# Expert rows gathered by a sorted table of tokens instead of scattered into slots, narrow slots one wide slot earlier, and three GpSimd drains in the expert stage

## What was changed

The scatter into `slots` and the loads from it go. The normalized rows are written once, in token order, to a DRAM array `rows_d`, with one padding row behind them. VectorE and TensorE turn the slot positions into a table of tokens by slot row (`sorted_i`): 32 small matmuls of one-hot matrices in the middle of `up` of group 2, and some vector operations on either side. GpSimd gathers the 39 row tiles by that table with indirect transfers, 15 ahead of the expert stage and 24 inside it. The order of slots changes so that the narrow ones come after wide slots 2, 4, ..., 14 and the stage ends with a wide one. GpSimd has a drain after slots 5, 11 and 17. The counts for routing are summed earlier (`prefix`, inside `down` of group 0); the last store of the shared result moves to ScalarE's queue with a semaphore of its own, and the first slot no longer waits for it; the second slot's rows are transposed earlier.

```diff
+    CHOSEN = 2 * TILES
...
-        if w >= 3 and w % 2:
-            SEQ.append((False, (w - 3) // 2))
+        if w >= 2 and w % 2 == 0:
+            SEQ.append((False, w // 2 - 1))
...
+        sorted_i = sb("sorted_i", [P, NBLK], I32)
...
-        slots = nc.dram_tensor("slots", (NBLK * P, ROW), F32, kind="Internal").ap()
+
+        rows_d = nc.dram_tensor("rows_d", (B * S + 1, ROW), F32, kind="Internal").ap()
...
+        SORT_AT = 2 * NF + 4
...
-                sp.dma_start(slots.rearrange("(b p) n -> p b n", p=P), padrow[:, :].rearrange("p (a n) -> p a n", a=1)
-                             .broadcast_to([P, NBLK, ROW])).then_inc(s["padded"], 16)
+                sp.dma_start(rows_d[B * S:, :], padrow[0:1, :]).then_inc(s["padded"], 16)
...
+                sp.wait_ge(s["ln2"], TILES)
+                sp.wait_ge(s["gates"], 1)
+                sp.dma_start(rows_d[0:B * S, :].rearrange("(t p) n -> p t n", p=P), xrows[:, :, :]).then_inc(s["rows_out"], 16)
...
-                sp.wait_ge(s["scat"], 2 * TILES * 16)
-                for q in range(AHEAD):
-                    sp.dma_start(xs[:, q, :], slots[ROWS[q] * P:(ROWS[q] + 1) * P, :]).then_inc(xs_in[q], 16)
+
+                sp.wait_ge(s["hp"], G * NF)
+                load_w1(sp, 2)
 
                 sp.wait_ge(s["half"], G)
                 sp.wait_ge(s["p_hi_out"], 16 * NPIECES)
@@ -406,10 +423,8 @@
                 for part in range(NF // W2_PART):
                     load_expert(0, part)
 
-                sp.wait_ge(s["hp"], G * NF)
-                load_w1(sp, 2)
                 sp.wait_ge(s["yp"], G * GT)
-                store(3)
+                load_w1n(sp, 0)
...
+                def gather(q):
+                    nc.gpsimd.indirect_dma_start(
+                        out=xs[:, q % XU, :], out_offset=None, in_=rows_d,
+                        in_offset=bass.IndirectOffsetOnAxis(ap=sorted_i[:, ROWS[q]:ROWS[q] + 1].bitcast(U32), axis=0)).then_inc(xs_in[q % XU], 16)
+
+                pool.wait_ge(s["rows_out"], 16)
                 pool.wait_ge(s["padded"], 16)
-                for t in range(TILES):
-                    for c in range(2):
-                        nc.gpsimd.indirect_dma_start(
-                            out=slots, out_offset=bass.IndirectOffsetOnAxis(ap=place[:, c, t:t + 1].bitcast(U32), axis=0),
-                            in_=xrows[:, t, :], in_offset=None).then_inc(s["scat"], 16)
+                pool.wait_ge(s["sorted_s"], 1)
+                for q in range(XU):
+                    gather(q)
 
                 nc.gpsimd.memset(nop[:, :], 0.0).then_inc(s["nopped"], 1)
                 last_token = pool.to_reg(B * S - 1)
-                pool.wait_ge(s["outst"], 16 * G)
+                pool.wait_ge(s["outst"], 16 * (G - 1))
+                pool.wait_ge(s["outst_last"], 16)
                 for n in range(NS):
                     for q in range(TILE0[n], TILE0[n + 1]):
                         pool.wait_ge(s["yw_s"], q + 1)
@@ -581,8 +599,13 @@
                             out=out_f, out_offset=bass.IndirectOffsetOnAxis(ap=xs[:, q % XU, C:C + 1].bitcast(U32), axis=0),
                             in_=yw[:, q % YW, :], in_offset=None, bounds_check=last_token, oob_is_err=False,
                             compute_op=ALU.add).then_inc(s["added"], 16)
-                pool.wait_ge(s["added"], 16 * NBLK)
-
+                    if n % 6 == 5:
+
+                        nc.gpsimd.drain()
+
+                    for q in range(XU, NBLK):
+                        if SLOT_OF[q - XU] == n - 1:
+                            gather(q)
...
+                nc.vector.tensor_tensor(xrows[:, :, C + 1:C + 1 + NE], rt["eq"][:, :, :], rt["tmp"][:, :, :], ALU.add).then_inc(s["gates"], 1)
...
-                shared_sum(0)
                 dve.wait_ge(s["rpre"], 1)
...
                 link(nc.vector.tensor_tensor(R["jump"], R["jump"], R["first"], ALU.subtract))
+                shared_sum(0)
...
+                for i, (op, n) in enumerate(((ALU.arith_shift_right, 7), (ALU.bitwise_and, P - 1))):
+                    link(nc.vector.tensor_scalar(split_i[:, i, :], place[:, :], n, None, op))
+                link(nc.vector.tensor_copy(split_f[:, :, :], split_i[:, :, :]))
+                numbers = lambda n: blockno[:, 0:n].rearrange("p (a e) -> p a e", a=1).broadcast_to([P, CHOSEN, n])
+                link(nc.vector.tensor_tensor(at_block[:, :, :], over(split_f[:, 0, :], NBLK), numbers(NBLK), ALU.is_equal))
+                for c in range(2):
+                    q = slice(c * TILES, (c + 1) * TILES)
+                    for i in range(2):
+                        nc.vector.tensor_tensor(who[:, q, i * NBLK:(i + 1) * NBLK], at_block[:, q, :], over(tokens[:, i, :], NBLK), ALU.mult).then_inc(s["who_s"], 1)
+                nc.vector.tensor_tensor(lanes[:, :, :], over(split_f[:, 1, :], P), numbers(P), ALU.is_equal).then_inc(s["who_s"], 1)
+
+                def sort_out():
+                    dve.wait_ge(s["table_p"], 1)
+                    v = bank_m[:, 2 * TE:2 * TE + 2 * NBLK].rearrange("p (j b) -> p j b", j=2)
+                    link(nc.vector.tensor_scalar(table[:, :], v[:, 0, :], float(P), float(NOBODY), ALU.mult, ALU.add))
+                    link(nc.vector.tensor_tensor(table[:, :], table[:, :], v[:, 1, :], ALU.add))
+                    nc.vector.tensor_copy(sorted_i[:, :], table[:, :]).then_inc(s["sorted_s"], 1)
...
+                        if n == SORT_AT:
+                            sort_out()
...
                         if i == 0:
-
-                            dve.wait_ge(s["outst"], 16 * G)
+                            dve.wait_ge(s["outst"], 16 * (G - 1))
+                        if i == UNIT0[1]:
+                            dve.wait_ge(s["outst_last"], 16)
...
-                def load_rows(q):
-                    if q >= XU:
-                        act.wait_ge(s["added"], 16 * TILE0[SLOT_OF[q - XU] + 1])
-                    act.dma_start(xs[:, q % XU, :], slots[ROWS[q] * P:(ROWS[q] + 1) * P, :]).then_inc(xs_in[q % XU], 16)
...
+                        if n == 0 and u == 1:
+                            rows_t(1)
...
                 rows_t(0)
+                act.wait_ge(s["ysum"], G * GT)
+                act.dma_start(out_v[:, (G - 1) * GT:, :], xall[:, (G - 1) * GT:, :]).then_inc(s["outst_last"], 16)
                 silu(0)
                 next_loads(0)
-                rows_t(1)
...
-                    for q in range(TILE0[n] + AHEAD, min(TILE0[n + 1] + AHEAD, NBLK)):
-                        load_rows(q)
...
+                        if g == 0 and f == NF - 2:
+                            prefix()
...
+                def sort():
+                    pe.wait_ge(s["who_s"], 5)
+                    for i in range(CHOSEN):
+                        last = nc.tensor.matmul(bank_m[:, 2 * TE:2 * TE + 2 * NBLK], lanes[:, i, :], who[:, i, :], start=i == 0, stop=i == CHOSEN - 1)
+                    last.then_inc(s["table_p"], 1)
...
+                    if n == SORT_AT:
+                        sort()
...
-                    if n == NF + 1:
-                        prefix()
...
+                        if n == 0 and u == 0:
+                            rows_t(1)
...
                 expert_up(0)
-                rows_t(1)
```

More of the change, by code:

```diff
@@ L136, in xattn_moe_kernel @@
         onesb = sb("onesb", [P, P], BF16)
-        iotas = sb("iotas", [P, NE + TILES + NBLK], I32)
+        iotas = sb("iotas", [P, NE + TILES + P], I32)
         ones8 = sb("ones8", [P, NE], F32)
@@ L142, in xattn_moe_kernel @@
         STEPS = NF // W2_PART
-        AHEAD = 8
         NPIECES = NE * NF * C // CW
@@ L181, in xattn_moe_kernel @@
         am = ExitStack()
+        so = ExitStack()
+        lanes = sb("lanes", [P, CHOSEN, P], BF16, so)
+        at_block = sb("at_block", [P, CHOSEN, NBLK], F32, so)
+        who = sb("who", [P, CHOSEN, 2 * NBLK], BF16, so)
+        so.close()
         xs = sb("xs", [P, XU, ROW], F32, am)
@@ L191, in xattn_moe_kernel @@
         falling = sb("falling", [P, NE], F32, ro)
-        blockno = sb("blockno", [P, NBLK], F32, ro)
+        blockno = sb("blockno", [P, P], F32, ro)
         cnti = sb("cnti", [P, NE], I32, ro)
@@ L199, in xattn_moe_kernel @@
         ebf = sb("ebf", [P, NS], F32, ro)
-        place = sb("place", [P, 2, TILES], I32, ro)
+        place = sb("place", [P, CHOSEN], I32, ro)
+        split_i = sb("split_i", [P, 2, CHOSEN], I32, ro)
+        split_f = sb("split_f", [P, 2, CHOSEN], F32, ro)
+        tokens_i = sb("tokens_i", [P, 2, TILES], I32, ro)
+        tokens = sb("tokens", [P, 2, TILES], F32, ro)
+        table = sb("table", [P, NBLK], F32, ro)
         ro.close()
@@ L219, in xattn_moe_kernel @@
                    sc mx ex rc nrm tp pt pv a_hi a_lo wo_d x2 ln2 dv_st dv_ag dv_rs dv_ms dv_nb
-                   ztp z_hi z_lo lg2 l2_s lgt lgc xb2 ws1_in ws2_in ws1_hi ws1_lo ws2_hi ws2_lo hp silu h_hi h_lo_pool h_lo_dve yp half ysum outst
```

(52 more changed lines are left out.)

## The computation

```python
x = x + attention(layernorm(x), ctx, ctx, mask)
h = layernorm(x).reshape(2048, 256)
probs = softmax(h @ Wg)                        # 8 experts
vals, idx = top_k(probs, 2)
weights = vals / (sum(vals) + 1e-9)
hpre = einsum('th,ehf->tef', h, W1) + b1       # 256 -> 1024
y = einsum('tef,efh->teh', silu(hpre), W2) + b2
out = einsum('te,teh->th', cw, y)              # cw: the two weights of a token, else 0
shared = silu(h @ Ws1 + bs1) @ Ws2 + bs2
x = x + out + 0.1 * shared
```

## The kernel as it stood

| | before |
|---|---|
| median of 3 runs | 663.76 us (662.14 to 664.89) |
| the profiled execution's own time | 662.24 us |
| span of the profiled execution | 660.5 us |
| PE busy | 614.9 us (93%) |
| POOL busy | 306.8 us (46%) |
| ACT busy | 373.3 us (57%) |
| DVE busy | 350.9 us (53%) |
| DMA through GpSimd's software queue | 8.81 MB, 7,248 packets |
| mean granted TensorE clock | 0.97 |

### Profiler output for the unedited kernel

How to read it: one execution, slowest core, us unless ns; L and a number is a source line. 1 busy time by engine, 2 the same in 40 slices (tenths; PEclk the granted TensorE clock), 3 DMA queues, 4 the chain that set the end, 5 groups by cost and what they waited for, 6 DMA issues and landing times.

```text
span 660.5 us, 13266 instructions
## 1 busy us (share of the span) xinstructions
PE 614.9 (93%) x4679; PEld 544.2 (82%) x4679; DVE 350.9 (53%) x724; ACT 373.3 (57%) x1036; POOL 306.8 (46%) x340
## 2 busy tenths in 40 slices
PE   7999999999999999999985599899999999999992
PEld 6777787678767976789874488899999999999992
DVE  4676447752776266746943041755546464646440
ACT  4778428752785187563443063674848475667540
POOL 4975618861887288452577400043331414233223
PEclk9999999999999999999997599899999999999997
DMA  8891433445335524000074237898898989897141
GB/s 269 260 256 41 117 125 129 142 146 163 113 115 179 167 101 145 2 0 33 1 250 163 74 99 224 289 384 249 227 321 226 330 254 299 288 266 267 22 140 16
DMA packets 65804, 113.81 MB, mean 172 GB/s; under 512 B 8684, under 2 KB 39180, under 8 KB 63820
## 3 DMA queue, kind: packets, MB, share of 16 engines
q1 hardware_dynamic: 46716, 68.17, 33.6%
q10 hardware_dynamic: 11776, 35.99, 14.7%
q0 software_dynamic: 7248, 8.81, 6.7%
HBM read 80.24 MB, written 33.62 MB: 172 GB/s over the span
## 4 chain that ended last, share of the span: by engine, by line
PE 71%; ACT 9%; issue 7%; DVE 5%; POOL 5%; DMA 1%; ACTq 0%; DVEq 0%; POOLq 0%
ACT pr L1043 7%; PE bank_t L293 4%; PE bank_t L291 4%; PE bank_t L292 4%; PE bank_s L291 4%; PE bank_s L293 4%; PE bank_s L292 4%; PE bank_s L1529 4%; PE bank_q L291 4%; PE bank_q L293 4%; PE bank_q L292 4%; PE bank_m L291 3%; PE bank_m L292 3%; PE bank_m L293 3%; PE bank_k L291 3%
## 5 line engine op out<-in xcount | busy, mean ns | idle before, releaser
L1043 ACT ACTIVATE pr<-bank_s,nmax 128x120 f32<-128x120 f32 x256 | 88.4, 371 | 42.8 <-DVE nmax L651 42.5
L579 POOL TENSOR_TENSOR nop<-nop 128x1 f32<-128x1 f32 x39 | 16.8, 430 | 199.0 <-DVE yw L971 196.7
L475 POOL TENSOR_TENSOR pr<-pr,rsum 128x480 f32<-128x480 f32 x64 | 62.7, 988 | 62.6 <-DVE rsum L655 62.2
L955 DVE TENSOR_TENSOR hh_lo<-hbT,hh_hi 128x512 fp32r<-128x512 f32 x78 | 53.8, 692 | 70.4 <-ACT hh_hi L1168 61.3
L1165 ACT ACTIVATE hbT<-bank_s,b_col 128x256 f32<-128x256 f32 (+1 forms) x120 | 42.7, 421 | 72.4 <-issue 31.6
L580 POOL DMA_INDIRECT out_dram<-yw,xs x39 | 61.7, 1581 | 8.4 <-POOL nop L579 7.3
L1043 ACT ACTIVATION_READ_ACCUMULATOR pr<-bank_s,nmax 128x1 f32 x256 | 55.5, 217 | 0.0
L1131 ACT ACTIVATE xg<-bank_s,bias_t 128x512 f32<-128x512 f32 x32 | 22.0, 689 | 58.5 <-PE bank_s L293 53.6
L1168 ACT ACTIVATE hh_hi<-hbT 128x512 fp32r<-128x512 f32 x78 | 49.3, 632 | 2.5
L1022 ACT ACTIVATE qh<-bank_q,bias_t 128x512 f32<-128x512 f32 x32 | 22.6, 706 | 42.4 <-PE bank_q L293 42.4
L651 DVE TENSOR_REDUCE nmax<-bank_s 128x4 f32<-128x480 f32 x64 | 38.9, 650 | 7.4 <-PE bank_s L1300 6.6
(11 more groups left out here) (353 smaller groups left out, 2166.4 us busy)
## 6 DMA issues: line engine op xcount, KB each, us to landing
praw<-in_L_ffn_W SPq DMA_DIRECT2D x32, 256.0 KB, 2.9
w2s<-zg_hi SPq DMA_DIRECT2D x32, 256.0 KB, 3.5
w2s<-zg_lo SPq DMA_DIRECT2D x32, 256.0 KB, 3.8
aT_hi<-w2s SPq DMA_DIRECT2D x32, 256.0 KB
aT_lo<-w2s SPq DMA_DIRECT2D x32, 256.0 KB
w2n_hi<-w2s ACTq DMA_DIRECT2D x6, 1024.0 KB
w2n_lo<-w2s ACTq DMA_DIRECT2D x6, 1024.0 KB
slots<-padrow SPq DMA_DIRECT2D x1, 5167.5 KB, 22.9
```

The costliest lines, as they stand in the source:

```text
L475: nc.gpsimd.tensor_tensor(pt, pt, rsum[:, n % 2, h, :].rearrange("p (t a) -> p t a", a=1).broadcast_to([P, GT, SK]), ALU.mult).then_inc(s[ ...
L955: nc.vector.tensor_tensor(hh_lo[:, n % 2, u, :], hbT[:, i % 4, :], hh_hi[:, n % 2, u, :].bitcast(F32), ALU.subtract).then_inc(s["hh_lo_s"], 1)
L1043: last = nc.scalar.activation(pr[:, n % 2, h, t, :], bank_s[h][:, t * SK:(t + 1) * SK], ACT.Exp, bias=nmax[st], accum_out=ssum[st])
```

## On the chip

Run time went down by 4.3%.

| | before | after |
|---|---|---|
| median of 8 runs | 664.01 us (662.14 to 665.09) | 635.03 us (633.77 to 635.76) |
| ratio | | 0.9565, 95% interval 0.955 to 0.958 |
| span of the profiled execution | 660.5 us | 632.0 us |
| mean granted TensorE clock | 0.97 | 0.994 |
| GpSimd's software queue | 8.81 MB, 7,248 packets | 9.76 MB, 7,584 packets |

The change makes the kernel 29 us faster. With TensorE's timeline the two spans can be laid side by side; each row of this table ends where TensorE takes up the next step. The times are worked out from the start of each step's first matmul; the last two rows meet at the end of the last one.

What follows compares the result with a forecast made beforehand. TensorE, 93% busy, was taken to bound the kernel. From 663.8 us, 23 came off for the scatters' pauses and 3 for the last-store wait, and 3.5 was added for routing: 641 us, range 634 to 655.

Steps and rivals of the forecast that it cites:

- Main cause: Down step of group 2: removing the 32 back-to-back scatters, with 15 gathers instead, gives back up to 23 us.
- instructions that arrive late: Down step of group 2: TensorE's pauses of 1 to 2 us read as late instructions while GpSimd's indirect transfers run.
- A burst of 19 us should cost little: Ahead of the expert stage: 15 gathers from near 341 us cost little, as TensorE ran 18 us after the first scatter.
- The 3.3 us pause at the start of the expert stage: Pause at 411.4 us: mostly removed because the first slot no longer waits for the last store; 3 us in the sum.
- the slot order and the earlier row loads: The other end of the slot order and the earlier row loads together change about 1 us.
- Routing on the path: Added on the path: 32 small matmuls, perhaps 2 us, and 1 to 2 us waiting for VectorE; 3.5 us in the sum.
- Drains and the other end of the slot order: Expert stage: drains fall on a GpSimd busy a third of it; slot order's other end with earlier row loads, about 1 us.
- -23 - 3 + 3.5: Whole kernel, in us: scatter pauses gone, last-store wait gone, routing matmuls and VectorE wait added, from 663.8 to 641.

## Afterwards

### Why the prediction was right or wrong

The forecast was 641 us with a range of 634 to 655, and faster with a chance of 0.90. Measured were 635.03 us against 664.01, ratio 0.9565: the direction and the range hold, the likeliest value was 6 us too slow.

**Main cause, right.** The forecast said that the 32 indirect scatters, which GpSimd issues back to back for 42.7 us, hold up TensorE in the down step of group 2 (the second half of the shared expert on the third group of four token tiles), and that 15 gathers in their place would hardly do so. In the traces that step falls from 36.1 to 11.5 us, 24.6 us of the 28.5 us between the spans; the forecast had up to 23. It had only the coincidence in time; the runs show the cause. With half of the scatters (the rows of each token's second expert left out) the step took 12.5 us, and the kernel 640.2 us instead of 662.7. With all 32 begun 9 us later the step took 12.9 us, but ScalarE stood idle for 34.5 us, some 25 of them with its input there, until 1.3 us after the last scatter, and the kernel took 663.2 us against 662.7. So the cost belongs to the unbroken run of indirect transfers, on whichever engine it meets. The forecast's reading of how it holds an engine, by instructions that arrive late, is not shown (see below).

**"A burst of 19 us should cost little": mis-sized.** It costs 8.1 us, in the up steps of group 3, because ScalarE does not start until 364.6 us with its input there from 357.7 us, and TensorE waits 6.4 us for it and comes back at the lower clock level. The forecast argued that TensorE had gone on for 18 us after the first scatter before it paused. That was misread: in the kernel before it had waited for ScalarE from 341.0 us, 10 us after the first scatter, for 0.8 us and then for 1.2 us, as ScalarE started four activations 1.4 to 2.9 us late. With six small memsets of GpSimd after each gather the standstill was gone and the kernel took 625.8 us, ratio 0.9439 instead of 0.9565. The price is not a constant: in a kernel that differed only later in the program, on a chip where the kernel before takes 656.96 us, the hold made these up steps 4.5 us longer instead of 8.1. The forecast carried this only in the width of its range.

**The 3.3 us pause at the start of the expert stage: right size, wrong cause.** The forecast gave it to VectorE's wait for the last store of the shared result. With that wait put back into the changed kernel the stretch from the first expert matmul to the first expert down step took 12.7 us instead of 12.3, where before it took 17.3. What removed the pause, by the traces, is the earlier transposing and copying of the second slot's rows: before, TensorE waited from 411.4 to 414.7 us for ScalarE's copy at 413.25 us and VectorE's subtraction behind it. VectorE's wait for the store stood behind that subtraction and ended at 415.0 us, after TensorE had gone on. The forecast had nothing for this but about 1 us for the slot order and the earlier row loads together. No run did the earlier transposing alone, so that it is the cause rests on the order of events in the traces. The stretch gained 5.0 us in all: 3.3 us are the pause, and most of the rest is the granted clock behind it, 0.65 over the next 4.2 us, in which 24 matmuls ran that take 2.9 us in the changed kernel.

**Routing on the path: too dear.** Predicted were 3 to 4 us for the 32 small matmuls and VectorE's one-hot products. The matmuls took 1.35 us (339.08 to 340.43), and TensorE had no wait for VectorE. Before the down step of group 2 the changed kernel is even 1.6 us ahead, as TensorE's waits of 0.8 and 1.2 us for ScalarE, during the scatters, are gone.

**Drains and the other end of the slot order: the term that was missed.** The forecast let the drains fall into idle time of GpSimd and gave them nothing. They do fall into idle time, but they gain at the end: from the last matmul to the end of the span 12.3 us became 5.8. The kernel before with the three drains alone took 656.95 us, ratio 0.9905: 7.6 us between the last issue and the end became 2.35, and 12.3 us from the last matmul became 7.0; the 1.2 us from there to 5.8 came with the rest of the change, and no run separates them. With 55 undrained indirect transfers instead of 71 it was 6.3 us, so each adds about 0.08 us to the end of the program. Moving the final wait to SyncE isn't needed for it. The rest of the expert stage grew by 1.0 us, in which TensorE has one wait of 1.2 us for VectorE's bias addition, at the end; the 24 gathers in the stage cost nothing to be seen.

Put together: the forecast's -23 - 3 + 3.5 gives 641.3. Measured in the same terms it is -24.6 for the step, +8.1 for the gathers' own hold, -5.0 for the first slots, -1.6 ahead of it, +1.0 in the stage and -6.5 at the end, together -28.6 (28.5 between the spans). The error in the hold (8 us too good) and the missed gain at the end (6.5 us too bad) nearly cancel, so the closeness of the value owes something to luck.

**What stays open** is how a run of indirect transfers holds an engine. The theory was that pages of an engine's program arrive late. For it speaks where TensorE's own pauses begin: in the kernel before, in the one with half of the scatters and in the one with the drains alone, the first late matmul is the 28th, 29th and 27th of the down step (at 349.5, 353.6 and 352.3 us), and the 28th is, counted in the compiled program, TensorE's instruction 5,120, 20 x 256 exactly (the records of the trace, of which a few can be missing, count to 5,115). TensorE's instruction queue moved 39 packets of together 0.64 MB, one for each 256 instructions. Against it speaks that the packet nearest to the pauses shows up at 346 to 347 us and took about 1 us, before the pauses begin at 349.5 us, and that no packet of an instruction queue, TensorE's or the other one, moved while an engine was held: none from 349.7 to 387.0 us in the kernel before, none from 344.2 to 387.6 us with the scatters begun later (ScalarE held until 383 us), none from 355.9 to 383.7 us in the changed kernel (ScalarE held until 364.6 us). A page that ended a hold by arriving should have left a packet there. Against it speaks also that with 96 more instructions ahead in TensorE's program it passed instruction 5,120 during the run without a pause, while ScalarE was held at up steps 18 and 19, where in the kernel before it was late at steps 20 to 23 and in the changed one at step 24. So late pages are unlikely, and the mechanism is open. Open is also whether it takes indirect transfers or any transfers of GpSimd's queue; no run had another kind in their place. The Trainium skill, page "Runtime: NRT & Kernel Launch", section on instruction fetch mechanics, says that engines refill their instruction memory in blocks of 16 KiB by a DMA queue of their own, and that this is mostly hidden. For TensorE the packets here agree in size (0.64 MB in 39). No run here shows the fetch itself waiting.

### What to carry to other kernels

When an engine stands still and the profile names no releaser ("issue", "remote" or "another core or an unknown queue"), look at whether GpSimd is issuing indirect transfers without a break at that time; here such a run cost TensorE about 25 us, by pauses of its own or by waiting for ScalarE. Shorten the run, or put other work of a few microseconds between the transfers: 15 gathers with gaps of 2.2 us cost nothing to be seen, 15 without cost 8 us (4.5 us on another chip). Look at every engine for it, not only at the busiest. A kernel with dozens of indirect transfers also pays at its end for those that were never drained; drains in GpSimd's idle time took 5.8 us off here.

### What the runs showed of the hardware

- A run of 32 indirect scatters, one each 1.27 us, held ScalarE four times by 1.4 to 2.9 us from 339.6 us on and TensorE from 349.5 to about 375 us in pauses of up to 1.8 us, or, started 9 us later, ScalarE in one piece until 383 us, some 25 us past its input. The two holds end 1 to 2 us after the run. In the changed kernel 15 gathers held ScalarE until 2.0 us after the last, 6.9 us past its input.
- With gaps of 2.2 us between 15 gathers neither ScalarE nor TensorE was held, though GpSimd was no less busy (10.3 of 11.7 us).
- No packet of an instruction queue moved during the long holds (none from 349.7 to 387.0 us in the kernel before).
- During TensorE's pauses its granted clock fell (0.62 as the mean of that step, 1.00 in the same step when it ran through), so a hold costs more than its own length.
- The end of the program took about 0.08 us longer for each indirect transfer since the last drain (8, 55 and 71 transfers: 2.35, 6.3 and 7.6 us).
- 96 semaphore increments in a row on TensorE took 12.3 us, 0.13 us each if no hold is in it.
